# Two transformer blocks on one core: first and last slots rebuilt, gates of the last batch kept on chip, inputs asked for a slot ahead, and an order of pieces for each kind of slot

## The chip, the core and the metric

One core of a Trainium2 chip runs the whole program. Its engines are TensorE (PE: matmuls, with PEld for weight loads), VectorE (DVE), ScalarE (ACT), GpSimd (POOL) and SyncE (SP, which issues the transfers); they run their own instruction streams in order and wait for one another by semaphores. The metric is the device time of one execution in microseconds, lower is better.

## What is computed

Eight sequences of 512 tokens with 128 features pass two layers. Each layer is `x = x + attention(layernorm(x))` and then `x = x + ffn(layernorm(x))`. Cut to its core:

```python
x = x + L0_attn(layernorm(x))   # latent q and kv, rotary parts added, 16 heads of 8, softmax, Wo
x = x + L0_ffn(layernorm(x))    # 8 experts, top 2 of a softmax, and 2 shared experts
x = x + L1_attn(layernorm(x))   # ternary weights, rms norms, rotary, 4 kv heads, causal softmax
x = x + L1_ffn(layernorm(x))    # 6 experts, top 2 of a sigmoid, and 1 shared expert
# an expert, with gate_e zero for tokens that did not choose it:
h = silu(xt @ w1[e].T) * (xt @ w3[e].T)
y = y + gate_e[:, None] * (h @ w2[e].T)
```

## The kernel before

The work is cut by sequence ("batch"), and four stages of different batches share a **slot**. Slot n prepares batch n (norm, projections, rotary, the keys' and queries' split in high and low halves, and their way through DRAM into the layout of the scores), runs the attention rounds of batch n-1, gathers batch n-2 (scales the heads, projects them, adds the residual, second norm, router) and runs the experts of batch n-3. Batches 0 to 7 are layer 0, 8 to 15 the same sequences in layer 1. So there are slots 0 to 18: slot 0 only prepares, rounds run in slots 1 to 16, slot 17 gathers and runs experts, slot 18 only runs experts. Layer 0 has 10 experts a batch, layer 1 has 7 (shared ones first).

A slot has 16 rounds of two steps ("halves", 0 to 31). Round j is one block of 128 keys of one group of four heads. In the even half TensorE makes the scores in PSUM banks 0 to 3 (L969, with the causal mask L973 in layer 1), ScalarE takes the exponential (L437), and in the odd half TensorE multiplies the round before with the values into bank 4 (`OB`, L987). After each group VectorE copies the heads out (`copy_heads`, L727). All other work is cut into named pieces that go behind a half: `PLAN` gives for each stage and layer the half of each piece, and every engine emits its part of the pieces in that order. Nothing else sets the order; each engine may run ahead of the others as far as its waits allow. Within a half, pieces of prepare come first, then gather, then experts. Names beginning with `a_` are of prepare, with `f_` of gather; `x` is one expert and `x_last` the last two down products and the sum into the batch.

The pieces share two PSUM banks, A (5) and B (6); `USES` tells which a piece writes. Each writer waits until the piece before it on that bank has been read (`free`). The down products of a batch add up in bank 7 (`YB`). An expert is `up` (six matmuls L1093 to L1095 into A and B), tanh on ScalarE (L492), two VectorE operations (L827, L833), the gate on GpSimd (L412, not for a shared one), and `down_to` (L1115) two experts later.

The gate of a token is needed by all 128 partitions: `f_gates` turns the gates, ScalarE copies them, SP writes them to DRAM (L370) and reads them back with a broadcast into `gate_cols` (L378). SP's stream of a slot is: input of this slot (L322, after the norm and the residual copy of the slot before), keys out and back (L339 to L350), queries out and back (L355 to L362), gates (L370, L378), then the store of the experts' batch (L383), which `add_out` (L754, L758) of the next slot waits for before it writes `x_mix`. A layer norm is `norm_stats` (L567 to L572) and `norm_apply` with an inverse root made of eleven short VectorE operations (`rstd`, L557 to L562), one chain for all statistics that are pending. A first block ahead of the program fills constants on GpSimd and writes the pad rows; then semaphores are cleared behind a barrier. All loads are issued by SP. In slot 1 the weights are split in high and low halves (`w_split`, L844, L845) and made ternary (`w_ternary`, turned by L1135).

## Time and profile before

| | us |
|---|---|
| median of 3 runs (1158.04 to 1162.24) | 1158.83 |
| the profiled execution | 1159.41 |
| its span in the trace | 1157.3 |
| TensorE busy | 942.8 (81%) |
| VectorE busy | 725.1 (63%) |
| ScalarE busy | 569.3 (49%) |
| GpSimd busy | 166.3 (14%) |

The numbers come from one profiled execution, whose span is 2.1 us shorter than its time. Busy times of TensorE are modelled from pipelined matmuls. Slots can be told apart in the trace by the fourth head copy: slot 0 ends at 44.2, slot 1 at 100.2, slot 2 at 149.3, slots 3 to 7 last 72.3 to 73.2 us each, slots 8 to 10 end at 583.2, 653.3 and 731.7, slots 11 to 15 last 61.1 to 62.7 each, slot 16 ends at 1093.5.

### The profile page before, as it was taken

The numbers are of one execution on the slowest core, as the hardware profiler recorded it, in microseconds if no ns is written. First come the engines' busy times: TensorE is split into PE (matmuls) and PEld (weight loads), VectorE is DVE, ScalarE is ACT, GpSimd is POOL, SyncE is SP. The second block draws the span as 40 slices with busy tenths as digits, with TensorE's granted clock in tenths as the row PEclk, the third lists the DMA queues.
The fourth block names the chain that finished last, engine by engine and source line by source line (L and its number), as shares of the span: only waits on it lengthen the run. The fifth ranks groups of instructions, "written<-read, shape, count | busy, mean of one in ns | idle before, by whom it ended". The sixth has DMA issues, their size and how long they took to land. (4 is left out here: it accounts for less than half of the span.)

```text
span 1157.3 us, 18114 instructions
## 1 busy us (share of the span) xinstructions
PE 942.8 (81%) x6622; PEld 448.6 (39%) x6629; DVE 725.1 (63%) x2075; ACT 569.3 (49%) x833; POOL 166.3 (14%) x138
## 2 busy tenths in 40 slices
PE   3567878889888898888888869788888879798966
PEld 1122233333333343334444435344444444354444
DVE  3385566576665766657667466575758585766574
ACT  1466755646556555565644434354544536354411
POOL 1000011112111121011211112110101111111123
PEclk9798999999999999998999989998999999999989
DMA  5211211303113030130301302113040404031202
GB/s 198 71 42 33 74 74 33 124 14 106 38 32 124 10 121 27 33 124 1 138 20 48 109 1 71 68 32 107 5 135 1 138 1 138 2 95 36 65 1 73
DMA packets 51940, 74.22 MB, mean 64 GB/s; under 512 B 3312, under 2 KB 49200, under 8 KB 49392
## 3 DMA queue, kind: packets, MB, share of 16 engines
q1 hardware_dynamic: 51824, 72.75, 19.3%
q8 instruction: 63, 1.03, 0.4%
q14 instruction: 53, 0.43, 0.1%
HBM read 55.47 MB, written 17.27 MB: 63 GB/s over the span
## 5 line engine op out<-in xcount | busy, mean ns | idle before, releaser
L437 ACT ACTIVATE prob<-ps 128x1024 f32<-128x1024 f32 (+3 forms) x512 | 421.6, 863 | 241.2 <-PE ps L973 122.4
L987 PE MATMUL ps<-prob,vals 128*32 128x512 f32 (+3 forms) x2048 | 247.8, 557 | 18.7 <-ACT prob L437 7.4
L969 PE MATMUL ps<-q_st,k_st 32*128 32x512 f16 (+3 forms) x1024 | 145.8, 355 | 27.6 <-ACT prob L437 20.8
L827 DVE SCALAR_TENSOR_TENSOR work<-work,ps 128x512 f32<-128x512 f32 x136 | 93.4, 686 | 111.8 <-ACT work L492 111.1
L492 ACT ACTIVATE work<-ps 128x512 f32<-128x512 f32 x136 | 81.3, 598 | 152.5 <-PE ps L1095 151.9
L1115 PEld LDWEIGHTS ps<-down,work 128*128 128x128 f32 x1088 | 143.9, 196 | 25.9 <-issue 9.9
L1115 PE MATMUL ps<-down,work 128*128 128x128 f32 x1088 | 147.0, 281 | 1.0 <-POOL work L412 1.0
L412 POOL TENSOR_TENSOR work<-work 128x512 f32<-128x512 f32 x56 | 74.5, 1330 | 460.9 <-DVE work L833 460.9
L1093 PE MATMUL ps<-f_hi,up_hi 128*128 128x512 f16 x272 | 110.8, 407 | 29.4 <-DVE vals L606 8.6
L412 POOL TENSOR_TENSOR work<-work,gate_cols 128x512 f32<-128x512 f32 x56 | 74.2, 1326 | 399.7 <-DVE work L833 392.3
L1094 PE MATMUL ps<-f_lo,up_hi 128*128 128x512 f16 x272 | 109.1, 401 | 0.0
L1095 PE MATMUL ps<-f_hi,up_lo 128*128 128x512 f16 x272 | 108.5, 399 | 0.0
L969 PEld LDWEIGHTS ps<-q_st,k_st 32*128 32x128 f16 x1024 | 40.6, 91 | 173.0 <-ACT prob L437 97.1
L833 DVE SCALAR_TENSOR_TENSOR work<-work,ps 128x512 f32<-128x512 f32 x136 | 93.6, 688 | 13.3
L727 DVE COPY o_sb<-ps 128x512 f32<-128x512 f32 x64 | 44.0, 688 | 77.7 <-PE ps L987 77.3
L973 PE MATMUL ps<-identb,future 128*128 128x128 bf16 x512 | 73.7, 226 | 0.0
L1093 PEld LDWEIGHTS ps<-f_hi,up_hi 128*128 128x128 f16 x272 | 27.2, 100 | 114.3 <-issue 29.2
L987 PEld LDWEIGHTS ps<-prob,vals 128*32 128x32 f32 x2048 | 41.9, 110 | 73.8 <-issue 46.1
L1071 PE MATMUL ps<-first,o_sb 128*128 128x128 f32 x256 | 37.4, 293 | 21.0 <-DVE y_tok L734 16.0
L973 PEld LDWEIGHTS ps<-identb,future 128*128 128x128 bf16 x512 | 29.1, 97 | 38.5 <-issue 26.5
L1095 PEld LDWEIGHTS ps<-f_hi,up_lo 128*128 128x128 f16 x272 | 27.9, 103 | 36.2 <-issue 7.3
L1071 PEld LDWEIGHTS ps<-first,o_sb 128*128 128x128 f32 x256 | 30.0, 150 | 26.8 <-issue 21.4
(174 smaller groups left out, 944.3 us busy)
## 6 DMA issues: line engine op xcount, KB each, us to landing
k_st<-k_rows SPq DMA_DIRECT2D x16, 512.0 KB, 4.1
q_st<-q_rows SPq DMA_DIRECT2D x16, 512.0 KB, 3.9
work<-g_rows SPq DMA_DIRECT2D x4, 2048.0 KB, 7.4
gate_cols<-g_rows SPq DMA_DIRECT2D x4, 2048.0 KB, 7.9
work<-g_rows SPq DMA_DIRECT2D x4, 1536.0 KB, 7.1
gate_cols<-g_rows SPq DMA_DIRECT2D x4, 1536.0 KB, 7.7
k_rows<-khi SPq DMA_DIRECT2D x32, 128.0 KB, 2.3
q_rows<-qhi SPq DMA_DIRECT2D x32, 128.0 KB, 3.0
```

The source lines that it names most:

```text
L412: nc.gpsimd.tensor_tensor(v[:, k % 4, :], v[:, k % 4, :], gate_cols[part(i, "experts")][:, e, :], ALU.mult).then_inc(sems["v_gated"], 1)
L437: A(prob[:, j % 3, 2 * half:2 * half + 2, q0:SEQ], ps[:, 2 * half:2 * half + 2, q0:SEQ], ACT.Exp, scale=SCORE_SCALE[layer]).then_inc(sems[ ...
L492: A(th[:, k % 2, :], ps[:, AB, :], ACT.Tanh, scale=0.5 / WS).then_inc(sems["tanh_made"], 1)
L827: V.scalar_tensor_tensor(u[:, k % 2, :], th[:, k % 2, :], 1.0, ps[:, AB, :], ALU.add, ALU.mult).then_inc(a_read, 1)
L833: V.scalar_tensor_tensor(v[:, k % 4, :], u[:, k % 2, :], 0.5 / (WS * WS), ps[:, BB, :], ALU.mult, ALU.mult).then_inc(b_read, 1)
L969: last = mm(ps[:, hh, q0:SEQ], k_st[head, own, g, kb * P:(kb + 1) * P], q_st[head, own, g, q0:SEQ], start=True, stop=not layer)
L973: last = mm(ps[:, hh, q0:q0 + P], future[:], identb[:], start=False, stop=True)
L987: last = mm(ps[32 * hh:32 * hh + 32, OB, q0:SEQ], vh, prob[:, j % 3, hh, q0:SEQ], start=kb == 0, stop=kb == NT - 1)
L1093: mm(ps[:, bank, :], hi, f_hi[n][:], start=True, stop=False)
L1094: mm(ps[:, bank, :], hi, f_lo[n][:], start=False, stop=False)
L1095: mm(ps[:, bank, :], lo, f_hi[n][:], start=False, stop=True).then_inc(full, 1)
L1115: last = mm(ps[:, YB, b * P:(b + 1) * P], v[:, k % 4, b * P:(b + 1) * P], down[:, n * P:(n + 1) * P], start=k == 0 and b == 0, stop=k == T ...
```

## The change

Five parts. **Start:** the first block is gone; its fills and pad writes are in the program, pads first. ScalarE issues the loads of `first` and `second` and does a first exponential; TensorE begins with 24 matmuls on the pads (`WARM`). The constants that VectorE casts have a semaphore of their own, and in slot 0 the projections of key, value and query use banks 0 to 4 (`SPARE`) and don't wait for A and B. **Input:** the load of the next slot's input is issued behind the keys' gather of this one. **Order:** the tables of `PLAN` are new, and slots 0 to 2, 8 to 10 and 16 to 18 have their own (`SPECIAL`), in which `x+` is an expert of the slot after. Slot 18's experts all stand in slot 17. **Last batch:** its gates stay in `gate`; each of its experts has a bank of its own (`LAST_BANKS`), GpSimd doesn't gate it, and `add_gated` adds the products with the gate as a factor per token. **Small:** the square of the heads goes to `f_xn` instead of `ropeA`.

```diff
+WARM = 24
...
+        {2: "a_stats", 5: "a_norm", 8: "a_turn", 9: "a_latent", 11: "a_rope_k", 12: "a_key",
...
+SPECIAL = {
+    0: {0: "a_stats a_norm a_turn a_latent a_rope_k a_key a_rope_q a_split_k a_query a_split_q a_value a_norms a_peak "
+           "a_flag a_shift"},
...
+    2 * BATCH + 1: {0: "x", 1: "f_out01 x x", 2: "f_out23", 3: "f_turn f_rms", 4: "f_project", 5: "x", 6: "f_stats f_norm",
+        7: "x", 8: "f_split f_logits f_scores f_choose0 f_choose1", 9: "f_choose2 x_last", 10: "x+", 11: "x+ x+",
+        12: "x+ x+ x+", 13: "x+ x_last+"},
+    2 * BATCH + 2: {}}
...
+LAST_BANKS = (YB, 0, 1, 2, 3, OB, AB)
+SPARE = dict(a_key={AB: 0}, a_value={BB: 1}, a_rope_q={AB: 2, BB: 3}, a_query={AB: OB})
...
-        with nc.Block() as block:
-            @block.gpsimd
-            def _(pool):
-
-                nc.gpsimd.memset(vals[0][:], 1.0)
-                nc.gpsimd.memset(vals[1][:], 1.0).then_inc(sems["pool_step"], 1)
-                nc.gpsimd.memset(rs[:], 1.0)
-                nc.gpsimd.memset(head_gain[:], 1.0)
-                nc.gpsimd.memset(pads[:, 0, :], 1.0)
-                nc.gpsimd.memset(pads[:, 1, :], 0.0).then_inc(pads_made, 1)
-
-            @block.sync
-            def _(sp):
-
-                sp.wait_ge(pads_made, 1)
-                sp.dma_start(part_rows(k_rows, PAD), pads[:, 0, :]).then_inc(pads_placed, 16)
-                sp.dma_start(part_rows(q_rows, PAD), pads[:, 1, :]).then_inc(pads_placed, 16)
-
...
+            def home(i, name, default):
+                return SPARE.get(name, {}).get(default, default) if numbers[i] == 0 else default
...
-                            if i:
-                                sp.wait_ge(sems["att_normed"], at("att_normed", i - 1))
-                                sp.wait_ge(sems["resid_kept"], at("resid_kept", i - 1))
-                            sp.dma_start(x_in[:], rows(i, "prepare", out if layer else t["x"]))\
-                                .then_inc(sems["x_loaded"], 16)
-                        if numbers[i] == 0:
-                            sp.dma_start(packs["first"][:], t["first"]).then_inc(first_loaded, 16)
-                            sp.dma_start(packs["second"][:], t["second"]).then_inc(second_loaded, 16)
-                            for tile_, name in weights:
-                                sp.dma_start(tile_[:], t[name]).then_inc(weights_loaded, 16)
+                            if numbers[i] == 0:
+                                sp.dma_start(x_in[:], rows(i, "prepare", t["x"])).then_inc(sems["x_loaded"], 16)
+                                sp.wait_ge(pads_made, 1)
+                                sp.dma_start(part_rows(k_rows, PAD), pads[:, 0, :]).then_inc(pads_placed, 16)
+                                sp.dma_start(part_rows(q_rows, PAD), pads[:, 1, :]).then_inc(pads_placed, 16)
+                                for tile_, name in weights:
+                                    sp.dma_start(tile_[:], t[name]).then_inc(weights_loaded, 16)
...
+                            if i + 1 < len(slots) and slots[i + 1]["prepare"] is not None:
+                                following = slots[i + 1]["prepare"]
+                                sp.wait_ge(sems["att_normed"], at("att_normed", i))
+                                sp.wait_ge(sems["resid_kept"], at("resid_kept", i))
+                                if following:
+                                    stored = i + 1 - BATCH + LAG["experts"]
+                                    sp.wait_ge(sems["x_stored"], at("x_stored", stored, 16))
+                                sp.dma_start(x_in[:], rows(i + 1, "prepare", out if following else t["x"]))\
+                                    .then_inc(sems["x_loaded"], 16)
...
-                        if layer is not None:
+                        if layer is not None and i < final - 1:
...
-                        if e < 0:
+                        if e < 0 or i == final:
                             return
...
+                        nc.gpsimd.memset(pads[:, 0, :], 1.0)
+                        nc.gpsimd.memset(pads[:, 1, :], 0.0).then_inc(pads_made, 1)
+                        nc.gpsimd.memset(rs[:], 1.0)
+                        nc.gpsimd.memset(head_gain[:], 1.0).then_inc(ones_made, 1)
+                        nc.gpsimd.memset(vals[0][:], 1.0)
+                        nc.gpsimd.memset(vals[1][:], 1.0).then_inc(vals_made, 1)
...
+                        act.dma_start(packs["first"][:], t["first"]).then_inc(first_loaded, 16)
+                        act.dma_start(packs["second"][:], t["second"]).then_inc(second_loaded, 16)
+                        act.wait_ge(pads_made, 1)
+                        A(qsq[:, 0:1], pads[:, 1, 0:1], ACT.Exp)
...
+                    def add_gated(i, layer):
+
+                        x_m = x_mix[part(i, "experts")]
+                        dve.wait_ge(sems["down_full"], at("down_full", i, SHARED[layer]))
+                        flat = x_m[:].rearrange("p t d -> p (t d)")
+                        link(V.tensor_tensor(flat, ps[:, YB, :], flat, ALU.add))
+                        dve.wait_ge(sems["gates_made"], at("gates_made", i - 1))
+                        for e in range(EXPERTS[layer]):
+                            k = SHARED[layer] + e
+                            dve.wait_ge(sems["down_full"], at("down_full", i, k + 1))
+                            settle()
+                            for b in range(NT):
+                                added = V.scalar_tensor_tensor(x_m[:, b, :], ps[:, LAST_BANKS[k], b * P:(b + 1) * P],
+                                                               gate[:, e, b:b + 1], x_m[:, b, :], ALU.mult, ALU.add)
+                                if e < EXPERTS[layer] - 1:
+                                    step(added)
+                        added.then_inc(sems["summed"], 1)
...
-                                        step(V.tensor_copy(blockones[:], blocks))
-                                        step(V.tensor_copy(identb[:], ident))
-                                        step(V.tensor_copy(future[:], causal))
-                                        settle()
+                                        V.tensor_copy(blockones[:], blocks).then_inc(consts_made, 1)
+                                        V.tensor_copy(identb[:], ident).then_inc(consts_made, 1)
+                                        V.tensor_copy(future[:], causal).then_inc(consts_made, 1)
...
+                        if name in SPARE and numbers[i] == 0:
+                            if name == "a_key":
+                                pe.wait_ge(a_read, use("A", i, "a_latent"))
+                            return
...
+                        if k == 0:
+                            pe.wait_ge(a_read, use("A", i - 1, "f_split"))
...
-                            last = mm(ps[:, YB, b * P:(b + 1) * P], v[:, k % 4, b * P:(b + 1) * P],
-                                      down[:, n * P:(n + 1) * P], start=k == 0 and b == 0,
-                                      stop=k == TOTAL[layer] - 1 and b == NT - 1, skip_group_check=True)
-                        last.then_inc(sems["down_full"], 1)
+                            whole = i == final
+                            done = mm(ps[:, LAST_BANKS[k] if whole else YB, b * P:(b + 1) * P],
+                                      v[:, k % 4, b * P:(b + 1) * P], down[:, n * P:(n + 1) * P],
+                                      start=whole or (k == 0 and b == 0),
+                                      stop=whole or (k == TOTAL[layer] - 1 and b == NT - 1), skip_group_check=True)
...
+                        pe.wait_ge(pads_made, 1)
+                        for _ in range(WARM):
+                            mm(ps[:, 0, :], pads[:, 0, 0:P], pads[:, 0, :], start=True, stop=True)
```

On TensorE at the start of the program, what stands there before (`first` and `second` are the packed constants, `xnT` and `ctT` the transposed norm and the latent):

```order
L1003 MATMUL ps<-first,a_xn 128x128 [waits att_normed,first_loaded]
L1003 MATMUL ps<-first,a_xn 128x128 x3
L1145 MATMUL ps<-xnT,first 128x512 [waits B_read]
L1148 MATMUL ps<-xnT,first 128x512 [waits B_read,A_read]
L1149 MATMUL ps<-xnT,first 128x512
L1152 MATMUL ps<-ctT,first 128x512 [waits A_read]
L1156 MATMUL ps<-first,ctT 128x128 [waits B_read]
L1156 MATMUL ps<-first,ctT 128x128 x3
L1163 MATMUL ps<-ctT,second 128x512 [waits B_read,A_read,second_loaded]
L1164 MATMUL ps<-ctT,second 128x512
```

and in the changed kernel:

```order
L1207 MATMUL ps<-pads 128x512 [waits pads_made]
L1207 MATMUL ps<-pads 128x512 x23
L1081 MATMUL ps<-first,a_xn 128x128 [waits att_normed,first_loaded]
L1081 MATMUL ps<-first,a_xn 128x128 x3
L1233 MATMUL ps<-xnT,first 128x512 [waits B_read]
L1236 MATMUL ps<-xnT,first 128x512 [waits B_read,A_read]
L1237 MATMUL ps<-xnT,first 128x512
L1240 MATMUL ps<-ctT,first 128x512 [waits A_read]
L1251 MATMUL ps<-ctT,second 128x512 [waits second_loaded]
L1252 MATMUL ps<-ctT,second 128x512
L1255 MATMUL ps<-ctT,second 128x512
L1244 MATMUL ps<-first,ctT 128x128 x4
```

The pad matmuls come first, the query's projections (L1251 to L1255) stand ahead of the value's (L1244), and they no longer wait for the banks.

On SP, at the end of a slot of layer 1 and the start of the next, before:

```order
L350 DMA k_st<-k_rows 128x4x512 [waits k_written,scores_full]
L355 DMA q_rows<-qhi 16x8x512 [waits hi_made]
L355 DMA q_rows<-qhi 16x8x512
L360 DMA q_rows<-qlo 16x8x512 [waits B_read]
L362 DMA q_st<-q_rows 128x4x512 [waits q_written]
L370 DMA g_rows<-gate_rows 24x128 [waits gates_placed,B_read]
L378 DMA work<-g_rows 128x3072 [waits gates_written,v_gated]
L383 DMA out<-x_mix 128x4x128 [waits summed]
L322 DMA x_in<-out 128x4x128 [waits resid_kept,att_normed]
```

and in the changed kernel:

```order
L379 DMA k_st<-k_rows 128x4x512 [waits k_written,scores_full]
L388 DMA x_in<-out 128x4x128 [waits x_stored,resid_kept,att_normed]
L393 DMA q_rows<-qhi 16x8x512 [waits hi_made]
L393 DMA q_rows<-qhi 16x8x512
L398 DMA q_rows<-qlo 16x8x512 [waits B_read]
L400 DMA q_st<-q_rows 128x4x512 [waits q_written]
L408 DMA g_rows<-gate_rows 24x128 [waits gates_placed,B_read]
L416 DMA work<-g_rows 128x3072 [waits gates_written,v_gated]
L421 DMA out<-x_mix 128x4x128 [waits summed]
```

The input's load stood behind the gates and the store; now it stands between the keys' gather and the queries.

On VectorE in a middle slot of layer 1, from the attention norm's end to the output's inverse root, before (`a_xn` is the norm of this slot's input, L740 to L742 the statistics of the heads):

```order
L578 SCALAR_TENSOR_TENSOR rs<-a_mv,rs 128x4 [waits dve_step]
L581 TENSOR_SCALAR a_xn<-x_in,rs 128x128 [waits dve_step]
L581 TENSOR_SCALAR a_xn<-x_in,rs 128x128 x3
L827 SCALAR_TENSOR_TENSOR work<-work,ps 128x512 [waits tanh_made]
L833 SCALAR_TENSOR_TENSOR work<-work,ps 128x512 [waits A_read,B_full]
L740 TENSOR_TENSOR ropeA<-y_tok 128x512 [waits B_read]
L741 TENSOR_REDUCE rs<-ropeA 128x4 [waits dve_step]
L742 TENSOR_SCALAR rs<-rs 128x4 [waits dve_step]
L557 TENSOR_SCALAR rs<-rs 128x4 [waits dve_step]
L558 TENSOR_SCALAR rs<-rs 128x4 [waits dve_step]
```

and in the changed kernel, from the inverse root on:

```order
L611 TENSOR_TENSOR rs<-rs 128x8 [waits dve_step]
L612 SCALAR_TENSOR_TENSOR rs<-rs 128x8 [waits dve_step]
L808 SCALAR_TENSOR_TENSOR x_mix<-ps,rs,x_att 128x128 [waits x_stored,B_full,dve_step]
L808 SCALAR_TENSOR_TENSOR x_mix<-ps,rs,x_att 128x128 x3
L877 SCALAR_TENSOR_TENSOR work<-work,ps 128x512 [waits tanh_made,B_read]
L883 SCALAR_TENSOR_TENSOR work<-work,ps 128x512 [waits A_read,B_full]
L628 SCALAR_TENSOR_TENSOR rs<-a_mv,rs 128x4
L631 TENSOR_SCALAR a_xn<-x_in,rs 128x128 [waits dve_step]
L631 TENSOR_SCALAR a_xn<-x_in,rs 128x128 x3
L877 SCALAR_TENSOR_TENSOR work<-work,ps 128x512 [waits tanh_made]
L883 SCALAR_TENSOR_TENSOR work<-work,ps 128x512 [waits A_read,B_full]
```

The norm of the input now stands behind the residual sum (L808) and an expert, and one inverse root over eight columns serves both.

## Rows read from the trace of the kernel before

**Rows 1.** the busy table by stretch: stretch, length, busy us of engines, clock, DMA

```profile
0.00:44.20 44.20, 14.79 (x32) 6.07 (x34) 15.99 (x46) 5.09 (x7) 4.15 (x11) 0.90 0.52 176
44.20:100.20 56.00, 41.05 (x230) 10.96 (x231) 34.09 (x103) 34.10 (x39) 1.27 (x1) 0.84 0.13 39
...
367.60:440.70 73.10, 62.07 (x407) 27.54 (x408) 46.30 (x120) 41.25 (x53) 11.42 (x9) 0.98 0.19 64
...
653.30:731.70 78.40, 63.91 (x464) 34.32 (x462) 47.62 (x135) 31.61 (x56) 11.31 (x9) 0.89 0.16 52
...
855.50:917.30 61.80, 53.03 (x422) 26.86 (x420) 41.66 (x129) 29.53 (x53) 9.07 (x7) 0.94 0.21 67
...
1041.70:1093.50 51.80, 48.18 (x400) 24.29 (x399) 30.26 (x92) 26.32 (x43) 7.96 (x6) 0.97 0.14 47
1093.50:1157.30 63.80, 41.85 (x240) 26.47 (x237) 37.83 (x104) 10.04 (x18) 15.47 (x12) 0.90 0.13 40
```

**Rows 2.** the timeline of slot 0: start, length, engine, line, operation, idle before

```profile
0.73 0.68 POOL L231 MEMSET vals<- 128x704 f32 x1 [0.29 <-POOLq L1300]
...
5.88 0.44 SPq L322 DMA_DIRECT2D x_in<-in_x  x1
...
13.73 1.09 PE L1003 MATMUL ps<-first,a_xn 128*128 128x128 f32 x4 [13.73 <-DVE a_xn L581]
...
14.90 1.28 ACT L442 ACT_TABLE_LOAD   x1 [14.90 <-PE ps L1003]
...
16.84 2.08 PE L1145 MATMUL ps<-xnT,first 128*128 128x512 f32 x2 [2.03 <-ACT xnT L442]
...
21.90 0.75 DVE L588 SCALAR_TENSOR_TENSOR ropeA<-ps,first,second 128x512 f32<-128x512 f32 x1 [6.23 <-PE ps L1148]
...
35.34 1.16 SPq L355 DMA_DIRECT2D q_rows<-qhi  x2
```

**Rows 3.** the chain that ended last, slot 16: start, length, what

```profile
1049.99 0.22 PE ps L1094
...
1060.54 0.43 PE ps L1094
```

**Rows 4.** the timeline of slot 1, the latent projection

```profile
56.24 1.13 PE L1145 MATMUL ps<-xnT,first 128*128 128x512 f32 x2
```

**Rows 5.** TensorE's waits in slot 1: for whom, total us, times, longest

```profile
PE ps L1135 <- issue: 3.4, 1, 3.4
```

**Rows 6.** TensorE's waits in slots 4 to 7, layer 0

```profile
PE ps L1003 <- DVE f_xn L581: 9.7, 4, 2.4
PE ps L1093 <- DVE vals L606: 6.9, 4, 1.7
```

**Rows 7.** TensorE's waits in slots 12 to 15, layer 1

```profile
PE ps L1071 <- DVE y_tok L734: 12.6, 4, 3.4
PE ps L1003 <- DVE work L827: 11.8, 8, 2.2
```

**Rows 8.** VectorE's waits in slots 12 to 15

```profile
DVE a_st L567 <- DMA x_in<-out: 7.6, 4, 2.2
```

**Rows 9.** GpSimd's waits in slots 17 and 18

```profile
POOL work L412 <- DMA gate_cols<-g_rows: 7.4, 1, 7.4
```

**Rows 10.** the timeline of VectorE, slot 16 and the end

```profile
1056.54 1.13 DVE L758 SCALAR_TENSOR_TENSOR x_mix<-ps,rs,x_att 128x128 f32<-128x128 f32 x4
...
1150.03 0.69 DVE L833 SCALAR_TENSOR_TENSOR work<-work,ps 128x512 f32<-128x512 f32 x1
1153.31 0.69 DVE L839 TENSOR_TENSOR x_mix<-ps,x_mix 128x512 f32<-128x512 f32 x1 [2.59 <-PE ps L1115]
```

**Rows 11.** DMA issues: out<-in, size each, median us from issue to landing

```profile
gate_cols<-g_rows SPq DMA_DIRECT2D x4, 1536.0 KB, 7.7
...
out<-x_mix SPq DMA_DIRECT2D x16, 256.0 KB, 4.1
...
third<-in_third SPq DMA_DIRECT2D x1, 144.0 KB, 7.0
```

168 lines of the change are left out of this document (108 added, 60 removed).

## The prediction

> **What bounds the kernel now.** I read the busy table by stretch first, then the waits of single stretches, then the timeline of the two ends. By stretch [rows 1], TensorE is busy for 62.1 of 73.1 us in a slot of layer 0 and 53.0 of 61.8 us in one of layer 1; ScalarE (41.3, 29.5) and VectorE (46.3, 41.7) have room. So a middle slot is TensorE's work plus 9 to 11 us in which it waits for the others. Five such slots of each layer stand in the program (3 to 7, 11 to 15), five at about 73 and five at about 62 us. The ends are another matter: slot 0 holds 14.8 us of TensorE in 44.2, slot 1 41.1 in 56.0, and what follows the last softmax (slots 17, 18) 41.9 in 63.8. The reader is to see that no single resource explains 1157.3 us, and that a change of order can win at most the waits. The profiled run took 1159.4 us, 2.1 around its span and 0.6 over the median of 1158.8, so the sum against it and against the median agree to 0.05%.
>
> **Slot 0: to the first score.** The chain is input, norm, projections, query, its way through DRAM, score [rows 2]. (a) The input is requested at 5.88 us, behind fills and pad writes that began at 0.73. The fills leave its way; one barrier stays, and I put the request at 1.3 (0.73 plus some 0.6 for a barrier): -4.6, between -3.6 and -4.9. (b) 24 added matmuls of 512 columns stand ahead of the first transpose on TensorE. Such a matmul costs 0.22 us at the high clock and 0.43 at the low one [rows 3], so 5.3 to 10.3 us; begun at 2.5 they end between 7.8 and 12.8, and the transpose is ready at 13.73 - 4.6 = 9.1. Given back: 0 to 3.7, I take 0.9. (c) The table load of 1.28 us after the first transpose [rows 2] moves under (a): -1.3. (d) The latent projection takes 2.08 us here and the same call 1.13 in slot 1 [rows 2, 4], the low and the high clock; if (b) wakes it, two such steps ahead of the first rope read save 1.9 (0 to -1.9). (e) From the first rope read at 21.90 to the query's writes at 35.34 are 13.4 us. With five banks of their own the matmuls run ahead, and VectorE is left with nine operations of 0.75 and a 0.65 us copy on ScalarE: 7.6, so -5.8 (half of it if the clock stays low). (f) The keys' gather and the next input now precede the query writes on SP: two issues and a wait that I price at +1.1. (g) For the constants of `second`, which now share the engines with the other weights, and for the key writes behind them, +0.9. Sum -10.7, between -6 and -13: slot 0 ends at 33.5.
>
> The Trainium skill says the following on (b) and (d) (TensorE: Matmul & The Clock Gate, What's actually happening): the array's default state is throttled, and activity releases it. By that rule the added matmuls buy (d); a chain of short matmuls with pauses may fall back, as it does after 16.84 in this trace. With the rule (d) is -1.9, without it 0.
>
> **Slots 1 and 2.** Today VectorE waits for slot 1's input, then the split of the weights and the ternary pass stand in front of what TensorE needs: it waits 3.4 us before the turn of the ternary weights [rows 5]. Now input, norm and split can run while slot 0 waits for its query. ScalarE's work alone is 34 us. I count -7 for slot 1, for the late last query part gives back some (0 to -11), and -3 for slot 2 (+1 to -5).
>
> **Middle slots, layer 0.** TensorE waits 9.7 us in four slots for the second norm (2.4 each) and 6.9 for the values copy (1.7 each) [rows 6]. The transpose moves three steps behind the norm instead of two, with projections ahead of it; the experts leave steps 7 to 16, so nothing asks for the bank just after the values copy. Against it stand three pairs of experts without a step between, each some 0.5 us of waiting, and a late gate turn at the slot's last step: +1.6. So -4.1 + 1.6 = -2.5 per slot, -12.5 for five (0 to -30).
>
> **Middle slots, layer 1.** VectorE waits 7.6 us in four slots for the input from DRAM (1.9 each), and TensorE behind it 12.6 (3.2 each) for the scaled heads [rows 7, 8]. The input is now asked for a slot ahead, so I leave 0.8 of the 3.2: -2.4. The transpose for the next slot's experts moves from step 12 to 22, far behind its norm at 6, and that of the keys from 18 to 20: of the 11.8 us that such transposes wait for VectorE in eight waits, the longest 2.2 [rows 7], I take 2.2 a slot. One rsqrt chain serves two norms. Given back: the first expert's second bank waits until the residual sum has read it, 2.2 us of which 1.2 are the store of the slot before (below), less 1.2 that the same sum costs today; and 0.6 where a head copy now stands behind the rotary work. -2.4 - 2.2 + 1.0 + 0.6 = -3.0 per slot, -15 for five (+3 to -30). For the mixed slots 8 to 10, of which the last takes 78.4 us with 63.9 of TensorE [rows 1], I count -7 together (+2 to -14).
>
> **The tail.** The last batch's gates go to DRAM and back today, and GpSimd waits 7.4 us for them [rows 9]; three experts' first halves hide a part, so -4.5. Two of slot 17's seven experts move into slot 16. An expert is six matmuls of 0.22 and its down product of about 0.9, 2.2 us: -4.4 here, and there +1.7, for slot 16 has 3.6 us of idle TensorE [rows 1]. Five experts run ahead of the norm, where TensorE waits today: -2.0. The price is the gated sum: today 3.3 us lie between the last expert's product (1150.72) and the end of the final add (1154.00); now VectorE adds one bank (0.69) and then six times four pieces, a group like that of the residual sum, which took 1.13 [rows 10], with its wait 1.2: 7.9, so +4.6. Sum -4.6, between +3 and -9.
>
> **Sum:** -10.7 - 7 - 3 - 12.5 - 15 - 7 - 4.6 = -59.8; 1159.4 - 59.8 = 1099.6 us.
>
> **Rivals.** First, only the ends move: a new order removes waits and makes as many, because the VectorE chain of dependent short operations keeps its length. Middle and mixed slots then give nothing, -10.7 - 7 - 3 - 4.6 = -25.3: 1134. For it: each wait today is a few tenths past a tie. Against it: the input wait of layer 1 is a transfer, not an order.
> Second, the waits go nearly all: 62.1 + 4 us per slot in layer 0 and 53.0 + 4 in layer 1 are -7 and -5 for each of five, -60 instead of -27.5: 1067. The low clock in such slots, a result of pauses, would go too.
> Third, slower: the store of a batch now waits behind the gates' broadcast. Gates are turned at step 31, SP reads them, issues a broadcast that took 7.7 us to land and then the store of 256 KB (4.1) [rows 11]. A small transfer behind a large one lands with it: `third`, 144 KB in the weights' queue, took 7.0 us. So the store lands about 10.3 us into the next slot, and the residual sum on VectorE, which waits for it, is ready at about 9 (layer 1) or 11 us (layer 0). Each us of further delay of the gates costs one in each of 14 slots. It would need 4.3 us more per slot to eat the 59.8; at 5 us it gives 1099.6 + 70 = 1170. Against it: VectorE has no expert left before its last choosing step, so gates should be ready in time.
> Fourth, a rule of the Trainium skill (DMA: Bandwidth & Descriptors, Issuing engines are not separate DMA queues): transfers from several engines interleave on the same 16 DMA engines. Loads on ScalarE's queue then share with the large weights on SP's, and `second`, which stands just ahead of `third` in one queue today [rows 11], would land up to 4 us later than alone: VectorE, which waits for it before its casts, would be some 2 us late at the first rope read, 1101.6 in all. That lies within the forecast's own range; I give it 0.2 of the forecast's 0.60.
>
> **How the numbers follow.** Forecast 1099.6: 0.60 (its own range 1078 to 1125). Only the ends, 1125 to 1150: 0.20. Nearly all waits gone, under 1078: 0.12. Slower by the store: 0.04. Order gives back what the ends win, within 0.5% (what a measurement of this kernel can just tell from no change): 0.04. Range 1072 to 1140. Faster 0.92, same 0.04, slower 0.04.
>
> **What would show it.** First score at 33.5 us, slot 1 ending near 82; middle slots of 70.5 and 59; VectorE's wait for the input from DRAM gone in layer 1; no wait of TensorE for the second norm; no gates landing in the tail and six groups of four adds after the last expert; span from the last head copy 57.5 us. It is wrong if the residual sum waits for the store, if the 24 matmuls end after 12 us, or if the middle slots keep 73 and 62.

## The result, and the profile after

The kernel after takes 1057.3 us (median of 4, 1056.7 to 1059.2), the kernel before 1159.9 (median of 4): a ratio of 0.911, 95% interval 0.908 to 0.913. That is -102.6 us where I forecast -59.8 and a range that ended at 1072. Its profiled execution took 1057.7 us with a span of 1055.9, so the stages below add up to -101.4. Ratios and medians leave out two executions in a slow state, of 1095.9 us in the run with the old tables of layer 1 and of 1634.7 us in the last run.

A slot ends here with its fourth head copy. The forecasts are those of the prediction's steps.

| stage | before, us | after, us | change | forecast |
| --- | --- | --- | --- | --- |
| slots 0 and 1 | 100.2 | 84.3 | -15.9 | -17.7 |
| slot 2 | 49.1 | 50.9 | +1.8 | -3 |
| slots 3 to 7 | 364.6 | 323.7 | **-40.9** | -12.5 |
| slots 8 to 10 | 217.8 | 204.3 | -13.5 | -7 |
| slots 11 to 15 | 310.0 | 285.4 | **-24.6** | -15 |
| slot 16 | 51.8 | 50.1 | -1.7 | +1.7 |
| slots 17, 18 | 63.8 | 57.2 | -6.6 | -6.3 |

The busy table by stretch of the kernel after, with the columns of [rows 1]: a slot of layer 0, the last mixed slot, a slot of layer 1, slot 16 and the tail.

```profile
264.70:329.40 64.70, 60.60 (x407) 27.23 (x408) 43.02 (x120) 41.09 (x53) 11.89 (x9) 1.00 0.22 70
595.80:663.20 67.40, 58.95 (x464) 31.13 (x462) 44.47 (x137) 31.76 (x55) 10.78 (x9) 0.96 0.20 64
778.80:836.50 57.70, 51.71 (x421) 27.49 (x420) 41.08 (x130) 30.26 (x52) 8.72 (x7) 0.94 0.21 70
948.60:998.70 50.10, 49.54 (x414) 24.86 (x413) 30.94 (x97) 28.36 (x46) 7.63 (x6) 1.00 0.21 67
998.70:1055.90 57.20, 36.39 (x224) 24.69 (x222) 39.86 (x123) 8.10 (x15) 7.57 (x6) 0.89 0.06 17
```

Against [rows 1] a slot of layer 0 keeps its TensorE work (62.1 to 60.6 us, the same 407 matmul records at a clock of 0.98 and 1.00) and loses its idle time, 11.0 to 4.1. In slot 16 TensorE is idle for half a microsecond. In layer 1 the gain is of two kinds, as the row of slots 12 to 15 together shows:

```profile
721.10:948.60 227.50, 205.42 (x1683) 109.32 (x1682) 164.41 (x516) 121.09 (x209) 34.87 (x28) 0.95 0.22 70
```

TensorE is idle for 5.5 us a slot, and for 9.3 in the same slots of the kernel before (its row stands with the early input below), and its modelled work fell by 1.6 us a slot, with 1683 matmul records against 1682 and the same granted clock of 0.95. Why it fell is open. TensorE's waits in slots 4 to 7, and behind the dots in slots 12 to 15, answer to [rows 6] and [rows 7]:

```profile
PE ps L1043 <- ACT prob L482: 4.2, 12, 0.6
PE ps L1183 <- DVE gate L864: 3.8, 4, 1.0
PE ps L1151 <- DVE o_sb L777: 1.9, 4, 0.5
PE ps L1251 <- DVE f_lo L816: 1.8, 4, 0.5
...
PE ps L1183 <- DVEq L770: 9.8, 4, 3.2
PE ps L1175 <- DVE x_mix L808: 3.9, 4, 1.4
PE ps L1280 <- ACT yT L521: 2.7, 4, 0.7
```

The waits for f_xn and vals are gone, and so are those for y_tok in layer 1. New are the gates' turn (L1183, about 1 us a slot in layer 0) and, in layer 1, 2.5 us a slot until VectorE is through a register read and a branch (L770). The DMA issues, columns as in [rows 11]:

```profile
out<-x_mix SPq DMA_DIRECT2D x16, 256.0 KB, 7.8
...
x_in<-out SPq DMA_DIRECT2D x8, 256.0 KB, 4.2
```

The store behind the gates' broadcast lands 7.8 us after its issue, as the third rival had it. The 4.1 of [rows 11] was one median over two groups: in the kernel before, the stores of slots 3 to 7 landed after 3.0 to 3.4 us, those of slots 11 to 15, where the store already followed the broadcast closely, after 8.2 to 8.9. Hardly anybody waits for it: VectorE does once in the whole run, for 0.4 us.

### The profile page after: what moved, and what is told of

It is laid out like the page before. It is cut to its first block and busy times, and to the rows that moved or that the text cites. A ratio compares the mean times of both kernels' runs of the same rounds, so it can differ in the third digit from the quotient of the medians.

```text
span 1055.9 us, 18153 instructions
## 1 busy us (share of the span) xinstructions
PE 920.8 (87%) x6643; PEld 443.6 (42%) x6651; DVE 697.9 (66%) x2088; ACT 572.0 (54%) x833; POOL 159.5 (15%) x132
## 5 line engine op out<-in xcount | busy, mean ns | idle before, releaser
L1061 PE MATMUL ps<-prob,vals 128*32 128x512 f32 (+3 forms) x2048 | 240.0, 537 | 7.3 <-DVE o_sb L777 2.9
L1043 PE MATMUL ps<-q_st,k_st 32*128 32x512 f16 (+3 forms) x1024 | 149.4, 356 | 26.1 <-ACT prob L482 18.3
L1175 PE MATMUL ps<-f_hi,up_hi 128*128 128x512 f16 x272 | 105.0, 386 | 17.1 <-DVE x_mix L808 6.7
L450 POOL TENSOR_TENSOR work<-work,gate_cols 128x512 f32<-128x512 f32 x50 | 65.5, 1311 | 277.2 <-DVE work L883 277.2
L1176 PE MATMUL ps<-f_lo,up_hi 128*128 128x512 f16 x272 | 103.5, 381 | 0.0
L1177 PE MATMUL ps<-f_hi,up_lo 128*128 128x512 f16 x272 | 103.3, 380 | 0.0
L1061 PEld LDWEIGHTS ps<-prob,vals 128*32 128x32 f32 x2048 | 43.2, 109 | 56.9 <-issue 33.5
L1175 PEld LDWEIGHTS ps<-f_hi,up_hi 128*128 128x128 f16 x272 | 26.4, 97 | 85.4 <-issue 17.8
L1151 PE MATMUL ps<-first,o_sb 128*128 128x128 f32 x256 | 40.1, 308 | 7.3 <-DVE y_tok L784 2.7
L437 POOL TENSOR_TENSOR x_att<-x_in,second 128x512 f32<-128x512 f32 x8 | 12.4, 1555 | 198.7 <-DVE x_mix L804 109.5
```

What stands on the lines that cost most here:

```text
L450: nc.gpsimd.tensor_tensor(v[:, k % 4, :], v[:, k % 4, :], gate_cols[part(i, "experts")][:, e, :], ALU.mult).then_inc(sems["v_gated"], 1)
L1043: last = mm(ps[:, hh, q0:SEQ], k_st[head, own, g, kb * P:(kb + 1) * P], q_st[head, own, g, q0:SEQ], start=True, stop=not layer)
L1061: last = mm(ps[32 * hh:32 * hh + 32, OB, q0:SEQ], vh, prob[:, j % 3, hh, q0:SEQ], start=kb == 0, stop=kb == NT - 1)
L1175: mm(ps[:, bank, :], hi, f_hi[n][:], start=True, stop=False)
L1176: mm(ps[:, bank, :], hi, f_lo[n][:], start=False, stop=False)
L1177: mm(ps[:, bank, :], lo, f_hi[n][:], start=False, stop=True).then_inc(full, 1)
```

## The experiments

**Is it the order of the middle slots?** First the three layer-0 tables of before in the kernel after:

```diff
-        {2: "a_stats", 5: "a_norm", 8: "a_turn", 9: "a_latent", 11: "a_rope_k", 12: "a_key", ...
+        {3: "a_stats", 5: "a_norm", 8: "a_turn", 9: "a_latent", 13: "a_rope_k a_key a_split_k a_value", ...
-        {0: "f_out01", 3: "f_out23", 5: "f_turn", 6: "f_project", 7: "f_stats", 10: "f_norm", 13: "f_split", ...
+        {0: "f_out01", 4: "f_out23", 5: "f_turn f_project", 6: "f_stats", 8: "f_norm", 10: "f_split", ...
-        {0: "x", 6: "x", 17: "x", 18: "x x", 23: "x x", 24: "x", ...
+        {1: "x", 4: "x", 7: "x x", 14: "x x", 19: "x", ...
```

> The kernel after, with only the three tables of layer 0 (prepare, gather, experts) put back to those of before; they serve slots 3 to 7 alone. Theory A, the order of the pieces made the gain of the layer-0 middle slots by itself: these slots return from 64.7 to about 73 us, the whole from 1057.3 to about 1098 (+41). Theory B, the order was worth what I forecast (2.5 us a slot) and the rest came with the input asked for a slot ahead and the other edits: about 1070 (+12.5), slots of 67.

Ratio to before 0.950 (0.945 to 0.954), median 1104.1; slots 3 to 7 take 73.8 us each. The whole layer-0 gain is gone although the input still comes a slot ahead. Next the same with the tables of layer 1:

```diff
-        {1: "a_stats", 5: "a_norm", 7: "a_turn", 8: "a_qkv", 10: "a_square a_rms", 13: "a_rope a_gain", ...
+        {2: "a_stats", 5: "a_norm", 7: "a_turn", 9: "a_qkv", 11: "a_square", 13: "a_rms", 15: "a_rope", ...
-        {1: "f_out01", 2: "f_out23", 4: "f_turn f_rms f_project", 6: "f_stats f_norm", 22: "f_split", ...
+        {4: "f_out01 f_out23", 6: "f_turn f_rms", 8: "f_project", 9: "f_stats", 11: "f_norm", 12: "f_split", ...
-        {4: "x", 5: "x", 8: "x", 12: "x", 18: "x", 24: "x", 25: "x", 30: "x_last"}))
+        {1: "x", 5: "x", 11: "x", 13: "x", 17: "x", 19: "x", 25: "x", 26: "x_last"}))
```

> The kernel after, with only the three tables of layer 1 put back; they serve slots 11 to 15 alone. The five slots gained 24.6 us in all. Theory A (order alone): 1057.3 + 25 = 1082. Theory B (the input a slot ahead took the 1.9 us input wait with it, so part of the gain stays): 1057.3 + 25 - 5 x 2 = 1072, and no wait of VectorE for the input in the trace.

0.932 (0.926 to 0.938): by the ratios 0.021, about 25 us, over the kernel after. That is about all of the gain of slots 11 to 15; as far as the interval tells, the early input alone keeps none of it.

**The input a slot ahead.** The request goes back to the start of its own slot, order as in the kernel after:

```diff
+                            if i:
+                                ...
+                                sp.dma_start(x_in[:], rows(i, "prepare", out if layer else t["x"]))\
+                                    .then_inc(sems["x_loaded"], 16)
...
-                                sp.dma_start(x_in[:], rows(i + 1, "prepare", out if following else t["x"]))\
-                                    .then_inc(sems["x_loaded"], 16)
```

> The kernel after, but each input is requested at the start of its own slot, as before. Theory A: layer 0 hardly moves (its statistics stand at step 2, some 4 us into the slot, and the transfer takes about 2.7), layer 1 has its statistics at step 1 and waits: +2 to +3 us in each of slots 9 to 15, slot 1 loses the overlap of slot 0 (+2): about 1057.3 + 18 = 1075. Theory B (the request a slot ahead carries the middle slots of layer 0 too): + 5 us or more in each of slots 3 to 7, over 1090.

0.975 (0.970 to 0.981), median 1132.7, some 75 us lost: slots 3 to 7 take 68.6, slots 8 to 10 73.2, slots 11 to 15 64.6, more than the 62.0 of the kernel before. SyncE's timeline at the end of slot 5 of this run:

```profile
340.05 0.34 SPq L405 DMA_DIRECT2D g_rows<-gate_rows  x1
341.71 0.34 SPq L413 DMA_DIRECT2D gate_cols<-g_rows  x1
342.46 0.38 SPq L418 DMA_DIRECT2D out<-x_mix  x1
342.94 0.59 SPq L365 DMA_DIRECT2D x_in<-in_x  x1
```

and VectorE's waits in slots 4 to 7 and, behind the dots, 12 to 15, with the landing time among the DMA issues last:

```profile
DVE a_st L614 <- DMA x_in<-in_x: 12.9, 4, 3.5
...
DVE a_st L614 <- DMA x_in<-out: 36.3, 4, 9.3
...
x_in<-out SPq DMA_DIRECT2D x8, 256.0 KB, 7.6
```

The new order turns the gates at step 31, so a request at the slot's start stands behind the gates' write, their broadcast of 2 MB and the store, and lands after 7.6 us instead of 4.2. VectorE waits 3.2 us a slot for it in layer 0 and 9.1 in layer 1. So one step of the change makes the other possible. Is it the distance or the place in the queue? Here the request stands behind the query gather, but ahead of the gates:

```diff
                                 .then_inc(sems["queries_placed"], 16)
+                            if i + 1 < len(slots) and slots[i + 1]["prepare"] is not None:
+                                ...
+                                sp.dma_start(x_in[:], rows(i + 1, "prepare", out if following else t["x"]))\
```

> The kernel after, but the next input is requested at the end of SyncE's attention work of the slot (behind the query writes and the query gather), still ahead of the gates and the store. With the request at the start of its own slot, behind the gates turned at step 31, the kernel lost some 70 us. Theory A: what counts is the place in SyncE's queue ahead of the gates; then nothing is lost here, 1057 to 1061. Theory B: it takes a transfer asked for most of a slot ahead; then a good part of the 70 us comes back, over 1080.

0.915 (0.911 to 0.920), slots 3 to 7 at 64.8: nothing is lost that can be told. It is the place ahead of the gates that counts.

**Which table?** Each of the three layer-0 tables alone, in the kernel after; the edits are the second, the third and the first pair of lines of the first diff above.

> The kernel after with the gather table of layer 0 alone put back (norm at step 8, its turn at 10, gates at 25). Theory A, the named waits add up: TensorE waits for the second norm again, 2.4 us a slot, +12: 1069. Theory B, the three tables work only together: 4 us or more a slot, over 1077.

> The kernel after with the experts' table of layer 0 alone put back (pairs at steps 7 and 14). Theory A: the values copy at step 13 is waited for again, 1.7 us a slot, +8.5: 1066. Theory B: the experts in steps 7 to 16 hold VectorE and both banks while norm and rotary work want them: 4 us or more a slot, over 1077.

> The kernel after with the prepare table of layer 0 alone put back (rotary key, key and values all at step 13, where the norm's turn now also stands). Theory A: one crowded step costs about 1.5 us a slot, +7.5: 1065. Theory B: over 4 us a slot, over 1077.

| layer-0 table of before | ratio (95%) | slots 3 to 7, us each |
| --- | --- | --- |
| none | 0.911 (0.908 to 0.913) | 64.7 |
| gather | 0.941 (0.935 to 0.947) | 70.8 |
| experts | 0.938 (0.931 to 0.944) | 69.5 |
| prepare | 0.945 (0.940 to 0.951) | 71.6 |
| all three | 0.950 (0.945 to 0.954) | 73.8 |

The single tables cost 6.1, 4.8 and 6.9 us a slot, 17.8 together, and all at once 9.1. They don't add: any one old table among the new ones costs half or more of what all three cost. Which piece of a table does it, and how much of it comes from old and new tables not fitting together, was not tried. TensorE's largest waits in slots 5 to 7, with the gather table of before:

```profile
PE ps L1175 <- DVE work L877: 5.8, 3, 2.0
PE ps L1081 <- DVE work L883: 2.9, 3, 1.0
```

and with the prepare table of before:

```profile
PE ps L1042 <- ACT prob L481: 7.3, 18, 0.6
PE ps L1250 <- DVE f_lo L815: 4.0, 3, 1.3
PE ps L1161 <- DVE norms L711: 3.8, 3, 1.3
```

The waits that I had named don't come back. With the gather table of before, norm and turn are two steps apart again, and TensorE waits for the experts' products, not for f_xn; with the experts' table of before it waits for GpSimd's gated products (1.6 us a slot) and for the low half of the second norm (1.5), not for vals.

**Named waits, one at a time, in the kernel before:**

```diff
-         {... 8: "f_norm", 10: "f_split", ...
+         {... 8: "f_norm", 11: "f_split", ...
-        {1: "x", 4: "x", 7: "x x", 14: "x x", 19: "x", ...
+        {1: "x", 4: "x", 7: "x x", 15: "x x", 19: "x", ...
```

> The kernel before with the two waits that I named for layer 0 loosened by two moves in its tables, nothing else: the turn behind the second norm one step later (10 to 11), the pair of experts behind the values copy one step later (14 to 15). Theory A, named waits can be taken one at a time: 2.4 + 1.7 us in each of slots 3 to 7, -20: 1139. Theory B, which the last three runs of single tables favour, each wait removed alone comes back at the next tie: -5 to +5, 1154 to 1164.

1.012 (1.008 to 1.017): slower by 1.2%, with slots 3 to 7 at 75.2. The second of the named waits was not even removed: TensorE still waits 1.6 us a slot for vals, now ahead of the query's projection:

```profile
PE ps L1163 <- DVE vals L606: 4.7, 3, 1.6
```

The first of the two moves alone, the first pair of lines of this diff:

> The kernel before with only the first of the two moves of the earlier run (the turn behind the second norm from step 10 to 11); both together cost 14 us. Theory A: the turn's wait of 2.4 us goes and comes back as TensorE's wait for the head copy, which now stands behind VectorE's low half of the second norm: +2 to +3 us in each of slots 3 to 7, near 1173, so this move did the harm. Theory B: the pair of experts did it: 1150 to 1160 here.

1.012 (1.005 to 1.019), slots 3 to 7 at 75.2 instead of 72.9. TensorE's waits in its slots 5 to 7, and behind the dots VectorE's:

```profile
PE ps L987 <- DVE o_sb L727: 9.4, 3, 3.1
PE ps L1093 <- DVE vals L606: 5.2, 3, 1.7
...
DVE f_lo L766 <- ACT f_hi L480: 9.7, 3, 3.8
```

The wait of 2.4 us for f_xn [rows 6] is gone. In its place VectorE, which runs its queue in order, waits 3.2 us for the high half, and TensorE waits 3.1 us for the head copy queued behind it. This move alone gives the whole loss of the pair.

**The early input alone, in the kernel before:**

```diff
-                            if i:
+                            if i == 0:
-                                ...
-                            sp.dma_start(x_in[:], rows(i, "prepare", out if layer else t["x"]))\
+                                sp.dma_start(x_in[:], rows(i, "prepare", t["x"])).then_inc(sems["x_loaded"], 16)
...
                                 .then_inc(sems["keys_placed"], 16)
+                            if i + 1 < len(slots) and slots[i + 1]["prepare"] is not None:
+                                ...
+                                sp.dma_start(x_in[:], rows(i + 1, "prepare", out if following else t["x"]))\
```

> The kernel before with the input requested a slot ahead (behind the key gather, as in the kernel after) and nothing else; the gates are turned at steps 25 and 26. My prediction put -2.4 us on each of the slots with a layer-1 input: 7 x 2.4 = -17, 1142. Theory B: with the old tables the wait only moves (the kernel after with old layer-1 tables has slots of 62.4 us, without any wait for the input): -3 to +2, about 1158.

0.998 (0.995 to 1.000): no change. TensorE's waits in its slots 12 to 15, and the busy row of that stretch:

```profile
PE ps L1009 <- DVE work L833: 14.4, 8, 1.9
PE ps L1029 <- DVE x_mix L764: 5.0, 4, 1.7
PE ps L1077 <- DVE y_tok L740: 4.6, 4, 1.2
...
793.40:1040.50 247.10, 217.16 (x1682) 113.81 (x1680) 166.20 (x517) 118.85 (x209) 36.25 (x28) 0.92 0.21 66
```

and the busy row of the same slots of the kernel before:

```profile
792.80:1041.70 248.90, 211.66 (x1682) 109.56 (x1680) 166.79 (x516) 118.29 (x209) 36.26 (x28) 0.95 0.21 65
```

The wait for the scaled heads fell from 12.6 us [rows 7] to 4.6, close to the 3.2 that I had left, and VectorE's wait for the input vanished. But the transposes wait 2.6 us longer (11.8 to 14.4), and TensorE's own work grew by 5.5 us at a granted clock of 0.92 instead of 0.95. TensorE's idle time fell by 7.3 us in four slots, the time by 1.8. So the waits did shrink here, and the lower clock took most of it back. Nor is it this execution alone: over the whole run the granted clock has a median of 0.934 in the ten executions of this kernel, and of 0.942 in the thirteen of the kernel before beside them.

**Both together, nothing else, in the kernel before** (the first diff, read the other way, and the last one):

> The kernel before with two things of the change and nothing else: the three layer-0 tables and the input requested a slot ahead. Measured so far: the tables without the request 68.3 us a slot, the request without the tables 73.2, both in the kernel after 64.7. Theory A (these two are sufficient together): slots 3 to 7 at 64.7, -41 from them; the mixed slots 8 to 10 now take pieces of new and old tables and may lose a few us: 1113 to 1125. Theory B (they also need the other edits): slots over 67.

0.954 (0.949 to 0.959), median 1110.3, 3 us below the lower end of theory A; slots 3 to 7 take 64.8, and the mixed slots lost nothing (215.5 against 217.8 us). The busy row of slots 4 to 7:

```profile
213.80:472.80 259.00, 242.40 (x1628) 108.73 (x1632) 172.08 (x480) 164.38 (x209) 47.48 (x36) 1.00 0.22 70
```

The four cases of layer 0 are now measured, in us a slot: old order 72.9, with the early input 72.9; new order with the late input 68.6 (in the kernel after), with both 64.8. For layer 1: 62.0; 61.6; 64.6; 57.1. For layer 1 the last two cases were measured in the kernel after alone: that order and early input are enough without the other edits is shown for layer 0 and not for layer 1. The tables of the mixed slots were not tried by themselves.

**The ends.** Without the pad matmuls:

```diff
-WARM = 24
+WARM = 0
```

> The kernel after without its 24 pad matmuls ahead of slot 0. If they wake the clock for the latent projection and the rotary pair: first rope read 1 to 2 us later, 1059. If the clock has fallen back by then anyway (the projections of slot 0 took 1.76 and 2.08 us in the kernel after, low-clock durations): the first transpose can start earlier or at the same time, 1056.5 to 1057.5, no change.

0.916 (0.912 to 0.920), an interval that touches that of the kernel after: inconclusive by time. In its trace the first rope read of slot 0 stands at 17.4 us and the first score at 37.0. Without the spare banks:

```diff
-SPARE = dict(a_key={AB: 0}, a_value={BB: 1}, a_rope_q={AB: 2, BB: 3}, a_query={AB: OB})
+SPARE = {}
```

> The kernel after without banks of their own for key, values, rotary and query products of slot 0. My prediction gave them 5.8 us of slot 0: 1063. Rival: most of the shorter query chain is the order of slot 0 and earlier constants, and the banks give 1 to 2 us: 1059.

0.912 (0.908 to 0.916): no difference that can be told. The timelines say more. The latent projection, the rotary pair, the first rope read and the first score of slot 0, in the profiled execution of the kernel after:

```profile
11.97 1.76 PE L1233 MATMUL ps<-xnT,first 128*128 128x512 f32 x2 [0.75 <-ACT xnT L487]
...
14.50 2.08 PE L1236 MATMUL ps<-xnT,first 128*128 128x512 f32 x2 [0.78 <-ACT ctT L491]
...
16.62 0.75 DVE L638 SCALAR_TENSOR_TENSOR ropeA<-ps,first,second 128x512 f32<-128x512 f32 x1 [5.77 <-PE ps L1236]
...
36.75 0.61 PE L1043 MATMUL ps<-q_st,k_st 32*128 32x512 f16 x4 [6.81 <-issue]
```

and in a later execution of the same kernel on another chip (below):

```profile
11.94 1.12 PE L1233 MATMUL ps<-xnT,first 128*128 128x512 f32 x2 [0.75 <-ACT xnT L487]
13.85 1.12 PE L1236 MATMUL ps<-xnT,first 128*128 128x512 f32 x2 [0.78 <-ACT ctT L491]
15.01 0.75 DVE L638 SCALAR_TENSOR_TENSOR ropeA<-ps,first,second 128x512 f32<-128x512 f32 x1 [4.19 <-PE ps L1236]
...
34.06 0.62 PE L1043 MATMUL ps<-q_st,k_st 32*128 32x512 f16 x4 [7.08 <-issue]
```

The granted clock of one stretch of both, first of the profiled execution of the kernel after, then of the later one:

```profile
12.40:19.10 6.70, 5.92 (x8) 2.02 (x7) 1.50 (x2) 0.69 (x1) 0.00 (x0) 0.50 0.81 276
12.40:19.10 6.70, 5.92 (x14) 2.39 (x13) 3.74 (x6) 1.45 (x3) 0.00 (x0) 1.00 0.87 289
```

With the clock kept high the first score stands at 34.1, otherwise at 36.7. Without spare banks, in an execution with the clock high, it stands at 35.0: they are worth some 0.9 us.

The last batch's gates through DRAM again, with their sum in one bank:

```diff
-            final = len(slots) - 1
+            final = len(slots) + 1
-        7: "x", 8: "f_split f_logits f_scores f_choose0 f_choose1", 9: "f_choose2 x_last", 10: "x+", ...
+        7: "x", 8: "f_split f_logits f_scores f_choose0 f_choose1", 9: "f_choose2 f_gates x_last", 10: "x+", ...
```

> The kernel after with the last batch's gates sent through DRAM again, its experts' sums in one bank and the gating on GpSimd; the order of pieces stays, five experts between the last choosing step and the end. My prediction: the removed wait for the gates is worth 4.5 us, the gated sum costs 4.6, so the same, 1057 +/- 1.5. Rival: the gates' way of some 12 us (write 4, broadcast 7.7) cannot hide behind the two ungated experts, 4.4 us: +4 to +8, 1062 to 1065.

0.910 (0.905 to 0.915), the same. The tail takes 58.7 us instead of 57.2. From slot 16's last head copy to the end of the last expert's product on VectorE it is 52.1 us against 45.9, and from there to the end of the sum 3.3 against 8.0: gates kept on chip win 6.2 and pay 4.7.

**Is the longest wait left in layer 1 worth something?** TensorE waits at a slot's end for VectorE's branch, though in the case not taken VectorE changes nothing:

```diff
+                            pe.wait_ge(sems["maxima_read"], at("maxima_read", i, 68))
                         with pe.Else():
                             pe.sem_inc(sems["maxima_full"], 68)
-                        pe.wait_ge(sems["maxima_read"], at("maxima_read", i, 68))
```

> The kernel after with one wait moved: TensorE waits for VectorE's register read and branch at a slot's end only inside the branch in which VectorE really changes the queries (not taken here). It stands for 2.5 us of TensorE in each of slots 11 to 15. Theory A: VectorE then still has the branch (2.75 us) ahead of the first head copy, which TensorE needs next, so 0 to 1 us a slot: 1052 to 1058. Theory B: the whole wait goes, also in slots 2 to 10: 1035 to 1045.

0.902 (0.897 to 0.908), median 1052.3. To be sure, the kernel after, this one, and this one with the choosing steps of layer 1 at 25 and 27, on one chip:

```diff
-         26: "f_logits f_scores f_choose0 f_choose1", 28: "f_choose2", 31: "f_gates"}),
+         25: "f_logits f_scores f_choose0 f_choose1", 27: "f_choose2", 31: "f_gates"}),
```

> The kernel after itself, unchanged, as the yardstick on the same chip for the two candidates: 1055 to 1062.

> The kernel with TensorE's wait for VectorE's branch moved inside the branch, beside the kernel after on the same chip. Theory A (only about 1 us in each of slots 11 to 15 and a little in the mixed slots, since TensorE waits next for the head copy behind the same branch): 3 to 7 us below the kernel after. Theory B (the earlier median of 1052 was chance): within 1 us of it.

> The same, with the choosing steps of layer 1 one step earlier (25 and 27 instead of 26 and 28), so that VectorE may reach its branch at the slot's end sooner; TensorE waits 1.8 us a slot for the head copy behind it. Theory A, that wait can be taken alone: -1 to -1.8 us in each of slots 11 to 15, 5 to 9 us below the run before. Theory B, what every single edit of a table showed so far: the wait comes back in front of an expert, 0 to +10.

Medians 1058.4 (0.9125, 0.9095 to 0.9155), **1050.0** (0.9043, 0.9017 to 0.9069) and 1055.4 (0.9089, 0.9063 to 0.9114). The moved wait wins 8.3 us and beats both kernels: by the slots, 5.8 in slots 11 to 15 and 2.4 in slots 8 to 10. TensorE's largest wait in its slots 12 to 15 is now

```profile
PE ps L1151 <- DVE o_sb L777: 7.9, 4, 2.4
```

for the head copy behind the same branch: in place of 10.3 us in four slots, 7.9. With the choosing steps moved by one step the median is 5.4 us higher, with intervals that just touch; slots 11 to 15 take 3.2 us more, and that wait is 9.4 us.

## Why the prediction was wrong, point by point

- **Middle slots, layer 0**, -2.5 a slot: this step failed, with 28 of the 43 us that the forecast lacked. The two waits (4.1) went as I said, and so did most of what I had left standing: TensorE's idle time in a slot fell from 11 to 4 us. I took two waits from the list and held the rest fixed. The runs show that the waits are not separable in either direction: the move that takes the first away in the old order costs 2.3 us a slot, and one old table in the new order costs 4.8 to 6.9. Nor did I price the early input in layer 0, where the trace of before shows no wait for it. With the late gates it is worth 3.9 us a slot; in the old order it is worth nothing.
- **Middle slots, layer 1**, -3.0: -4.9 measured. The term "-2.4 for the input" is refuted as a term of its own: alone it gave -0.4 a slot, since of the 1.8 us by which TensorE's idle time fell the lower clock took 1.4 back, which the sum has no term for. With the new order it is worth 7.5, since without it that order is slower than the old one. The transposes' -2.2 was too small: their wait of 11.8 us for L827 [rows 7], 2.9 a slot, is gone, and 0.3 a slot is left of a second one, for L833. Not foreseen was the branch, 2.5 us a slot given back at L1183. Its repair is worth about half of that.
- **Mixed slots**, -7: -13.5, the same error; the last of the three (78.4 to 67.4) has most of it.
- **Slot 0**: first score at 36.7, forecast 33.5. Request at 1.26 and pads from 2.3 to 9.2 were right, and so was the table load, now at 2.2. The input needed 4.1 us to land, with weights, pads and constants under way beside it, so the first transpose came at 10.6 and not at 10.0. The clock step (d) was missed in this execution: the first rope read stands at 16.6, where the steps add up to 15.0; in the execution with the high clock it stands at 15.0. My reason for (d) misread the trace of before: there the projections at 16.84 did not fall back, for the granted clock rose for the first time at 24.8, and the four transposes at 13.73 already took 1.09 us [rows 2], against 0.63 with the high clock. From the first rope read to the query's writes it is 10.1 us, where I said 7.6, or 10.5 with the clock low; with the clock high it is 8.8. The spare banks were the wrong reason for it: 0.9 us of my 5.8. What gave the rest was not separated. The SyncE step (f) was about right: with the input requested behind the queries, and the clock high, the first score stands at 33.35 instead of 34.1 us, 0.7 for my 1.1. Slots 0 and 1 together gave -15.9 of -17.7, since slot 1 gave 8.5 and not 7.
- **Slot 2**, -3: +1.8, mostly a new wait of 1.9 us for the gates at its last step. Slot 16 won 1.7 instead of losing 1.7. I had charged it two whole experts, 4.4 us; its trace holds 60 matmuls of the experts' first products where it held 46, and as many of the down products as before (56), at a granted clock of 1.00 and not 0.97. TensorE is busy for 49.5 of its 50.1 us.
- **The tail**, -6.3 for slots 17 and 18: -6.6. The gated sum takes 8.0 us against my 7.9. That the total held is in part luck: the removed gates' way is worth 6.2 and not 4.5, so the two terms of the moved experts together gave 5.1 and not 6.4.
- **The rivals.** The second (the waits go nearly all: 62.1 + 4 and 53.0 + 4) named what happened in layer 0: 4.1 us of idle time are left in a slot, and its 66.1 stands against 64.7 measured. In layer 1 its 57.0 hits the 57.1 by luck: 5.5 us of idle time are left, and TensorE's work is 51.4 us and not 53.0. Its low clock did not go there (0.95 in slots 12 to 15 before and after), only in layer 0 (0.98 to 1.00) and in the last mixed slot (0.89 to 0.96). I gave it 0.12 because I trusted the list of waits over the sum of TensorE's work. The third's mechanism exists (store landing at 7.8) almost without a reader that waits; it bites the input instead, as soon as that stands behind the broadcast. The first and the one in which the order gives back what the ends win are out. By the rule of the Trainium skill (DMA: Bandwidth & Descriptors, Issuing engines are not separate DMA queues) that I had weighed, `second` would have come late; it landed 6.7 us after its issue at 1.71 (7.1 in the kernel before), ahead of the casts at 10.4, and held nobody up.

## What to carry to other kernels

In a slot whose engines pass work around in a ring, don't price a new order by the waits that it takes away one by one. Set beside that sum the busiest engine's own work plus a few microseconds (4.1 and 5.5 a slot were left here), and give this bound a larger chance than I did when all of a slot is laid out anew. For a single moved piece expect less than the wait in the list: of the four tried here one made the kernel slower, one changed nothing, one seems to have lost 5 us, and one, the moved wait, gained half of it. Ask of each engine's in-order queue what now stands ahead of a request: here a load of 4 us cost 75 us in all when it stood behind the late gates. A wait that guards only a branch not taken belongs inside the branch.

## What the runs showed of the hardware that I had not expected

- Whether the clock stays high behind the pad matmuls differs from execution to execution. 14 profiled executions have the 24 pad matmuls, counting those of kernels with other edits. In all of them the clock rose from its low to its high level (1.2 to 2.4 GHz) while the pads ran: one pad matmul takes 0.63 us at first and 0.38 us at the end. By the Trainium skill (TensorE: Matmul & The Clock Gate, What's actually happening) activity releases the throttle. For the pads the traces agree, but the level that they reached did not always last. In six executions the clock was still high through the projections that begin at 11.9 to 12.1 us (1.12 us for a pair, rope read at 15.0 to 15.2); in eight it was low again by 12.5 us (2.08 us for the rotary pair, rope read at 16.6 to 17.0), though TensorE had paused for no more than 1.6 us at a time. The eight are those in which it had risen early, at 5.0 to 5.7 us; in the six it rose at 6.5 to 8.0. Without pads, in one execution, it was low until 18.5 us, with a rope read at 17.4.
- Slot 2, too, with the same instructions, took 49.6 us in one execution and 53.6 in another, at a granted clock of 1.00 and of 0.88. What decides it stays open.
- Fewer pauses did not always bring a higher clock: with the early input alone TensorE waited 7.3 us less in slots 12 to 15 and ran at 0.92 instead of 0.95. Why was not tried.
- A 256 KB load or store issued 0.4 to 1.2 us behind the issue of a 1.5 to 2 MB broadcast landed 6.2 to 8.9 us after its own issue in the kernels before and after and in the one without the early request; one issued 8 us or more behind it landed after 2.3 to 6.3 us.
- The branch on VectorE is dear in one layer only. From the end of the compare-and-branch (L743) to the engine's next instruction 0.15 to 0.5 us pass in slots 0 to 7 and in slot 15 of the kernel after, and 2.7 to 3.0 us in most of slots 8 to 14 (4.8 in slot 9). The kernel before has the same split, 0.15 to 0.5 us up to slot 7 and 2.7 to 3.1 from slot 8 on, so the new order met a pause that was there. What makes it long was not tried.
